# Values, first queries and the last heads' exponentials of a four-layer attention kernel, moved and reshaped

## The chip, the cores and the metric

The kernel runs on one core of one Trainium2 chip. The time is the device time of one execution in microseconds, from the first to the last instruction with what lies around it. TensorE (PE in the profile) multiplies matrices, VectorE (DVE), ScalarE (ACT) and GpSimd (POOL) work on tiles, SyncE (SP) issues transfers. ACT and GpSimd issue transfers too, each from a queue of its own.

## The reference

Four layers, each an attention over 2048 tokens of 128 features, multiplied by a gate and added to the input. Only layers 0 and 3 have 16 heads of 8 features; they share the code that is changed.

```python
xn = _layernorm(x, axis=-1)
q, k, v = xn @ Wq + bq, xn @ Wk + bk, xn @ Wv + bv   # layer 0: 16 heads of 8
scores = jnp.einsum('bhtd,bhsd->bhts', q, k) * scale
attn = jax.nn.softmax(scores, axis=-1)               # layer 3: causal, with rope, no biases
out = jnp.einsum('bhts,bhsd->bhtd', attn, v)
s = out.transpose(0, 2, 1, 3).reshape(B, T, C) @ Wo + bo
h = ((xn @ weight) @ aux_weight1) @ aux_weight2      # layer 0's feed-forward
x = x + s * silu(tanh(h + bias))
```

## The kernel before

Each layer is a few stages; a stage ends with a barrier of all five engines, for which every engine first drains its own queue. Layer 0 has a stage of projections (`head_projections`, L290) and one of heads (`attention_heads`, L533); so has layer 3.

The projections make the queries and keys in eight steps of 128 x 512, each split into three bf16 parts (high and middle by ScalarE, L399 and L411, the rest and the low part by VectorE, L453 and L463), so that a bf16 product of stacked parts is as good as one in float32. SP stores head 0's 8 rows of each part to DRAM (L334, `first_stored`). When the queries' rows are there, GpSimd loads head 0's query stacks from DRAM (L342, `first_queries`): for each of two halves of the 128 partitions, one load of two copies of 24 rows (192 KB) and one of 8 rows (32 KB). In layer 3 the values are also made in this stage (TensorE L375, copied by ScalarE L417).

The heads stage begins with head 0's keys: SP loads the half for the scores (L670, `first_loaded`), GpSimd the half for the maxima (L742, `first_by_pool`), three loads each (two of 96 KB, three copies of 8 rows, and one of 32 KB). SP then stores the other 15 heads' rows of all six parts (L673, six transfers of 480 KB), waits for them, and loads the stacks of head 1 (L677, ten loads) and so on through the heads, in buffers that three heads share in turn.

For each head TensorE fills the two pairs of banks of `pM` with scores (L779), of which VectorE takes the row maxima (L914 in layer 0, L922 and L925 in layer 3). The negated maxima go through DRAM as three more rows of the query stack. Then the scores less their maxima are made anew, 512 columns at a time, in a ring of four PSUM banks `pS` (L803), ScalarE takes exponentials into `probs` (L888), and TensorE sums them with the values (L819, four products a unit of 128 keys, accumulated in `pO`). The maxima run about one and a half heads ahead of the scores; TensorE's program interleaves them in an order fixed when it is written. In head 15, the last, no maxima are left to fill.

In layer 0 the heads stage also carries a feed of sixteen steps (`FirstFeedForward`, L967, `STEPS`): four each for the three products of the feed-forward (L989, L996) and for the attention's values. The last two kinds are four products of 128 columns, each with a bias product of its own (L996, L997). They use the ring `pS` before the scores need it. Six steps stand ahead of the first fill, the other ten between fills. GpSimd's first use of the values (`take_v`, L699) waits for the whole feed.

What sets the start of the stage is this: head 0's first fill waits for the first loads (`first_by_pool` counts the queries and GpSimd's keys, seven loads), and head 0's scores for SP's three keys.

## Time and profile before

| | us |
|---|---|
| three runs | 1927.03, 1927.70, 1927.84 |
| median | 1927.7 |
| profiled execution | 1926.05 |
| its span, first to last instruction | 1924.3 |
| mean granted TensorE clock, share of 2.4 GHz | 0.922 |
| TensorE busy | 1642.4 (85%) |
| VectorE busy | 1424.2 (74%) |
| ScalarE busy | 1109.3 (58%) |
| GpSimd busy | 345.9 (18%) |

The profile is of one execution. The span is the time from the first to the last instruction; 1.75 us of the execution's time lie around it. Layer 0's heads stage runs from 42 to 733 us, layer 3's projections end at 1426 and its heads stage follows to about 1850. A share of busy time is a mean over stages that have different limits, so that the places that change are read by themselves.

### The profile page before, as it was taken

What the parts mean: (1) busy time and instruction counts of PE and PEld (TensorE: products, weight loads), DVE (VectorE), ACT (ScalarE), POOL (GpSimd) and SP (SyncE); (2) the same over time, 40 slices, a digit from 0 to 9 for tenths busy, and PEclk for the clock granted to TensorE, in tenths of its full rate; (3) what the DMA queues carried; (4) which work ended last, traced back from release to release, by engine and by line L of the source; (5) the groups of instructions that cost most, each with busy time, mean ns of one, the idle gap of its engine ahead of it and who ended that gap; (6) DMA issues with size and microseconds to landing.
All of it is one profiled execution on the core that took longest, in us unless ns stands there. A gap on an engine that the chain in (4) does not pass through costs nothing. (4 is left out here: it accounts for less than half of the span.)

```text
span 1924.3 us, 28631 instructions
## 1 busy us (share of the span) xinstructions
PE 1642.4 (85%) x9625; PEld 643.9 (33%) x9625; DVE 1424.2 (74%) x2695; ACT 1109.3 (58%) x2259; POOL 345.9 (18%) x642
## 2 busy tenths in 40 slices
PE   3899999999999985789996787677358999899987
PEld 1422222222222214334445444576221222222246
DVE  4889999999999915855556234723778999999825
ACT  3268888888888882322222433235123777777754
POOL 2003000100010000000001444532021333322233
PEclk8889999999999997899996999789566999999989
DMA  3211111111111021063214378634321111111132
GB/s 97 73 45 58 56 46 64 65 56 47 54 55 35 3 48 69 0 119 95 93 49 173 109 238 309 217 88 113 146 85 42 50 50 50 48 45 56 36 83 70
DMA packets 77997, 155.63 MB, mean 81 GB/s; under 512 B 18192, under 2 KB 35472, under 8 KB 74156
## 3 DMA queue, kind: packets, MB, share of 16 engines
q1 hardware_dynamic: 63894, 124.71, 20.6%
q0 software_dynamic: 13872, 29.00, 5.1%
q8 instruction: 78, 1.28, 0.3%
q14 instruction: 67, 0.55, 0.1%
q10 hardware_dynamic: 86, 0.09, 0.0%
HBM read 104.33 MB, written 48.89 MB: 80 GB/s over the span
## 5 line engine op out<-in xcount | busy, mean ns | idle before, releaser
L888 ACT ACTIVATE heads_probs<-heads_pS 128x512 f32<-128x512 f32 (+3 forms) x1664 | 819.4, 578 | 168.8 <-PE heads_pS L803 161.1
L914 DVE TENSOR_REDUCE heads_run_max<-heads_pM 128x1 f32<-128x1024 f32 x512 | 601.0, 1218 | 30.8 <-PE heads_pM L779 22.2
L819 PE MATMUL heads_pO<-heads_probs,heads_vh 128*32 128x512 f32 (+2 forms) x3328 | 445.1, 582 | 0.8 <-ACT heads_probs L888 0.7
L779 PE MATMUL heads_pM<-heads_ks,heads_qs 56*128 56x512 bf16 (+3 forms) x1040 | 315.7, 378 | 28.8 <-DVE heads_run_max L925 8.5
L803 PE MATMUL heads_pS<-heads_qs,heads_ks 59*128 59x512 bf16 (+3 forms) x1040 | 292.6, 368 | 0.8 <-ACT heads_probs L888 0.8
L925 DVE TENSOR_REDUCE heads_run_max<-heads_pM 128x1 f32<-128x512 f32 x384 | 246.5, 683 | 7.1 <-PE heads_pM L779 7.1
L779 PE MATMUL heads_pM<-heads_k_first,heads_q_first 56*128 56x512 bf16 x624 | 193.4, 387 | 26.2 <-DMA heads_k_first<-k_parts_dram 10.7
L803 PE MATMUL heads_pS<-heads_q_first,heads_k_first 59*128 59x512 bf16 x624 | 178.8, 376 | 4.6 <-ACT heads_probs L888 4.6
L803 PEld LDWEIGHTS heads_pS<-heads_qs,heads_ks 59*128 59x128 bf16 x1040 | 76.8, 93 | 267.5 <-ACT heads_probs L888 230.0
L1653 DVE TENSOR_REDUCE second_row_max<-second_banks 128x1 f32<-128x2048 f32 (+15 forms) x16 | 20.6, 1290 | 156.3 <-PE second_banks L1611 125.8
L922 DVE CUSTOM_DVE_ANT_0 heads_masked_out<-heads_pM,heads_mask_end 128x128 bf16<-128x128 f32 (+3 forms) x256 | 121.2, 486 | 18.6 <-PE heads_pM L779 15.9
L719 POOL TENSOR_SCALAR_AFFINE_SELECT heads_probs<-heads_probs 128x128 f32<-128x128 f32 x256 | 72.7, 291 | 271.9 <-ACT heads_probs L888 267.1
L1441 ACT ACTIVATE top_act_gate<-top_pG 128x512 f32<-128x512 f32 x68 | 40.6, 597 | 137.0 <-PE top_pU L1397 137.0
L779 PEld LDWEIGHTS heads_pM<-heads_ks,heads_qs 56*128 56x128 bf16 x1040 | 67.4, 94 | 153.2 <-DVE heads_run_max L914 70.9
L803 PEld LDWEIGHTS heads_pS<-heads_q_first,heads_k_first 59*128 59x128 bf16 x624 | 46.7, 94 | 173.9 <-ACT heads_probs L888 152.6
L1475 DVE TENSOR_TENSOR top_hidden<-top_act_gate,top_pU 128x512 f32<-128x512 f32 x68 | 46.7, 686 | 76.1 <-ACT top_act_gate L1441 76.1
L2152 POOL DMA_INDIRECT k_x_slots_dram<-k_xn,k_place_i x32 | 31.5, 984 | 388.2 <-DVE k_place_i L2021 360.4
L819 PEld LDWEIGHTS heads_pO<-heads_probs,heads_vh 128*32 128x32 f32 x3328 | 65.9, 108 | 99.7 <-issue 79.4
L615 POOL CAST heads_max_parts<-heads_neg_max 128x16 bf16<-128x16 f32 x16 | 3.2, 197 | 428.0 <-DVE heads_neg_max L931 428.0
L779 PEld LDWEIGHTS heads_pM<-heads_k_first,heads_q_first 56*128 56x128 bf16 x624 | 41.6, 94 | 111.9 <-DVE heads_run_max L914 46.1
L1396 PE MATMUL top_pG<-k_xnT,k_gate 128*128 128x512 f32 x128 | 66.3, 600 | 4.2 <-PEq L67 4.2
L1899 PE MATMUL second_banks<-second_w,second_hT 128*96 128x128 f32 x384 | 54.9, 290 | 15.0 <-ACT second_hT L1950 8.4
(386 smaller groups left out, 2002.5 us busy)
## 6 DMA issues: line engine op xcount, KB each, us to landing
top_weights<-k_comb_dram SPq DMA_DIRECT2D x128, 128.0 KB, 3.0
second_w<-in_L_W_dram SPq DMA_DIRECT2D x12, 1024.0 KB, 9.5
k_hid_slots_dram<-k_zeros SPq DMA_DIRECT2D x8, 1152.0 KB, 4.4
k_h_slots_dram<-second_work SPq DMA_DIRECT2D x48, 192.0 KB
second_work<-k_hid_slots_dram SPq DMA_DIRECT2D x48, 192.0 KB
heads_qs<-k_parts_dram SPq DMA_DIRECT2D x40, 192.0 KB
heads_ks<-k_parts_dram SPq DMA_DIRECT2D x80, 96.0 KB
k_parts_dram<-heads_part SPq DMA_DIRECT2D x12, 480.0 KB, 5.7
```

The costliest lines, as they stand in the source:

```text
L719: pool.affine_select(probs[u % 2][:, at:at + P], probs[u % 2][:, at:at + P], [[1, P]], ALU.is_ge, 0.0, base=0, channel_multiplier=-1)\
L779: mm = pe.matmul(pM[:, bank_of(c, j, k), 0:w], qs[c % ROUND][rows, i * P:(i + 1) * P], ks[c % ROUND][rows, b * BLK:b * BLK + w], start=Tru ...
L803: pe.matmul(pS[:, slot, 0:c1 - c0], ks[c % ROUND][rows, u * P:(u + 1) * P], qs[c % ROUND][rows, c0:c1], start=True, stop=True).then_inc(sc ...
L819: mm = pe.matmul(pO[k * 32:k * 32 + VW, o:BLK], vh[c][:, t, at:at + VW], probs[u % 2][:, k * BLK + o:(k + 1) * BLK], start=first_chunk[u] ...
L888: act.activation(probs[u % 2][:, k * BLK + c0 - b * BLK:(k + 1) * BLK], pS[:, slot, 0:c1 - c0], ACT.Exp)\
L914: dve.reduce_max(run_max[:, i, blocks[0][0] // 2:blocks[0][0] // 2 + 1], both.rearrange("p k c -> p (k c)"), AX.X).then_inc(taken, 2)
L922: dve.tensor_tensor_reduce(masked_out[:, i % TPB, 0:w], pM[:, bank, 0:w], mask_end[:, BLK - w:BLK], 1.0, LOWEST, ALU.add, ALU.max, run_max ...
L925: dve.reduce_max(run_max[:, i, b:b + 1], pM[:, bank, 0:w], AX.X).then_inc(taken, 1)
L1396: pe.matmul(pG[:, m % 2, :], gw, x, start=True, stop=True)
L1441: act.activation(act_gate[:, m % 2, :], pG[:, m % 2, :], ACT.Silu).then_inc(gated, 1)
L1475: mix = dve.tensor_tensor(hidden[:, m % 2, :], act_gate[:, m % 2, :], pU[:, m % 2, :], ALU.mult)
L1899: pe.matmul(pY[0:R, n % 2, 0:D], hT[:, n % 2, f, :], w[:, e, f * D:(f + 1) * D], start=(f == 0), stop=False)
```

## The change

Three parts.

The values of layer 0 are made at the end of its projections. TensorE adds, after its eight steps, four blocks: one bias product 512 wide and four value products 128 wide, into `pv`, which has four banks in layer 0 now. ScalarE copies blocks 0 and 1 to `K.v` and VectorE blocks 2 and 3, each after its last part. The feed has twelve steps, and its last four have one bias product 512 wide instead of four of 128. GpSimd no longer waits for the feed before `take_v`.

The first queries are issued by ScalarE's queue at the start of the heads stage, in both layers, and no longer by GpSimd in the projections. They count on `first_loaded`, seven loads now, and `first_by_pool` has three. SP waits for all seven before it stores the other heads' rows.

In the last head two chunks of scores go to two neighbouring banks (three such pairs, taken from `pM` and `pS`), and one exponential takes both, 1024 columns. In layer 0 that is 32 exponentials and not 64, in layer 3 24 and not 40. TensorE is four chunks of scores ahead of the sums there.

```diff
@@ head_projections
-        pv = S.ps("pv", [P, 2, BLK])
+        pv = S.ps("pv", [P, 2 if rope else NB, BLK])
...
             pool.memset(K.first_k[HALF // 2:HALF, :], 1.0).then_inc(ones_in, 1)
-            pool.wait_ge(first_stored[0], 16 * PARTS)
-            for dst, src in first_queries(K):
-                pool.dma_start(dst, src).then_inc(K.first_by_pool[bool(rope)], 16)
...
+            for c in range(0 if rope else NB):
+                pe.matmul(pv[:, c, :], K.ident[:, :], bv.unsqueeze(1).broadcast_to([P, TPB, D]), start=True, stop=False)
+                for t in range(TPB):
+                    mm = pe.matmul(pv[:, c, t * P:(t + 1) * P], K.xnT[:, (c * TPB + t) * P:(c * TPB + t + 1) * P], wv,
+                                   start=False, stop=t == TPB - 1)
+                mm.then_inc(vproj, 1)
...
-            if rope:
-                for c in range(NB):
-                    act.wait_ge(vproj, c + 1)
-                    act.activation(*v_block(c), ACT.Copy).then_inc(vkept, 1)
+            for c in range(NB if rope else NB // 2):
+                act.wait_ge(vproj, c + 1)
+                act.activation(*v_block(c), ACT.Copy).then_inc(vkept, 1)
...
+            for c in range(0 if rope else NB // 2, 0 if rope else NB):
+                dve.wait_ge(vproj, c + 1)
+                dve.tensor_copy(*v_block(c)).then_inc(v_taken, 1)
@@ attention_heads
-        LOADS, FIRST_LOADS, FIRST_BY_POOL = 10, len(PRODUCTS), 4 + len(PRODUCTS)
+        LOADS, FIRST_LOADS, FIRST_BY_POOL = 10, 4 + len(PRODUCTS), len(PRODUCTS)
...
+        LAST = HEADS - 1
+        WIDE = [(pM, 0), (pS, 0), (pS, 2)] if causal else [(pM, 0), (pM, 2), (pS, 0)]
+        AHEAD = 4
...
             for dst, src in first_keys(K, 0):
                 sp.dma_start(dst, src).then_inc(K.first_loaded[causal], 16)
+            sp.wait_ge(K.first_loaded[causal], 16 * FIRST_LOADS)
             for w in range(2):
                 for a in range(PARTS):
                     sp.dma_start(K.parts[w][1:, a, :, :], K.parts_made[w][a][HD:, :]).then_inc(others_stored, 16)
...
-            if feed:
-                pool.wait_ge(feed.ffn_kept, feed.STEPS)
             take_v(0, 0)
...
+            def score_last(p, c, n):
...
+                if n % 2 == 0:
+                    if n >= 2 * len(WIDE):
+                        pe.wait_ge(exped, EVENTS * LAST + n - 2 * len(WIDE) + 3)
+                    elif WIDE[n // 2][0] is pS:
+                        pe.wait_ge(exped, EVENTS * LAST + 1)
...
+            def last_head():
+
+                for n in range(0, NC, 2):
+                    u, k = chunks[n][:2]
+                    if not causal and n == 2:
+                        keep_sums(LAST - 1)
+                    act.wait_ge(scored, EVENTS * LAST + n + 3)
+                    if k == 0:
+                        act.wait_ge(used, NU * LAST + u + 1)
+                    whole = [(offset(n), 2 * BLK)] if offset(n + 1) == 0 else [(offset(n), BLK), (BLK + offset(n + 1), 2 * BLK)]
+                    for c0, c1 in whole:
+                        act.activation(probs[u % 2][:, k * BLK + c0:k * BLK + c1], wide_banks(n)[:, c0:c1], ACT.Exp)\
+                           .then_inc(exped, 2 // len(whole))
...
+            act.wait_ge(K.first_stored[causal][0], 16 * PARTS)
+            for dst, src in first_queries(K):
+                act.dma_start(dst, src).then_inc(K.first_loaded[causal], 16)
             if feed:
                 feed.act_all(act)
@@ FirstFeedForward
-    STEPS = 4 * NB
+    STEPS = 3 * NB
...
+            pe.matmul(self.ring[:, m % ring, :], K.ident[:, :], K.row["L0_ffn_bias"].unsqueeze(1).broadcast_to([P, TPB, D]),
+                      start=True, stop=False)
```

SP at the start of layer 0's heads: `k_first` is the stack of head 0's keys, `parts0` and `parts1` the rows of queries and keys, `qs1` head 1's query stack. Before:

```order
17 L670 DMA heads0_k_first<-k_parts1_dram 24x1x2048 [waits first_stored0_k]
18 L670 DMA heads0_k_first<-k_parts1_dram 24x1x2048
19 L670 DMA heads0_k_first<-k_parts1_dram 8x2048
20 L673 DMA k_parts0_dram<-heads0_part00 15x8x2048
21 L673 DMA k_parts0_dram<-heads0_part01 15x8x2048
```

And now:

```order
18 L685 DMA heads0_k_first<-k_parts1_dram 24x1x2048
19 L685 DMA heads0_k_first<-k_parts1_dram 8x2048
20 L689 DMA k_parts0_dram<-heads0_part00 15x8x2048 [waits first_loaded0]
21 L689 DMA k_parts0_dram<-heads0_part01 15x8x2048
22 L689 DMA k_parts0_dram<-heads0_part02 15x8x2048
```

The order is the same; a wait for `first_loaded` stands ahead of the first of the six stores, and with it ahead of everything behind that on SP.

ScalarE at the same place; `probs` takes the feed's copies. Before:

```order
18 L411 ACTIVATE heads0_part11<-proj0_rest,k_narrow 128x512 [waits proj0_r1] x2
19 L64 UNCONDITIONAL_BRANCH
20 L864 UNCONDITIONAL_BRANCH [waits barrier_Pool_Activation_PE_DVE_SP_release]
21 L1007 ACTIVATE heads0_probs0<-heads0_pS 128x512 [waits heads0_ffn] x4
22 L1007 ACTIVATE heads0_probs1<-heads0_pS 128x512 [waits heads0_ffn] x4
```

And now:

```order
19 L419 ACTIVATE k_v<-proj0_pv 128x512 [waits proj0_vproj] x2
20 L64 UNCONDITIONAL_BRANCH
21 L896 UNCONDITIONAL_BRANCH [waits barrier_Pool_Activation_PE_DVE_SP_release]
22 L942 DMA heads0_q_first<-k_parts0_dram 48x1x2048 [waits first_stored0_q]
23 L942 DMA heads0_q_first<-k_parts0_dram 8x2048
24 L942 DMA heads0_q_first<-k_parts0_dram 48x1x2048
25 L942 DMA heads0_q_first<-k_parts0_dram 8x2048
26 L1058 ACTIVATE heads0_probs0<-heads0_pS 128x512 [waits proj0_v_taken] x4
```

Two copies of values have come in ahead of the barrier, and the four loads of the first queries ahead of the feed's copies. (The last row's wait is printed under a name that the semaphore's number has in the stage before; it is the feed's.)

ScalarE at the end of layer 0's heads stage: `probs` takes the exponentials, `ot` the sums of a head. Before:

```order
84 L888 ACTIVATE heads_probs<-heads_pS 128x512 x52
85 L869 ACTIVATE heads_max_rows<-heads_pS 48x128
86 L888 ACTIVATE heads_probs<-heads_pS 128x512 x12
87 L874 ACTIVATE heads_ot<-heads_pO 128x512
88 L888 ACTIVATE heads_probs<-heads_pS 128x512 x61
89 L874 ACTIVATE heads_ot<-heads_pO 128x512
```

And now:

```order
89 L901 ACTIVATE heads_max_rows<-heads_pS 48x128
90 L937 ACTIVATE heads_probs<-heads_pS 128x512 x9
91 L919 ACTIVATE heads_probs<-heads_pM 128x1024
92 L906 ACTIVATE heads_ot<-heads_pO 128x512
93 L919 ACTIVATE heads_probs<-heads_pM 128x1024
94 L919 ACTIVATE heads_probs<-heads_pS 128x1024
95 L919 ACTIVATE heads_probs<-heads_pM 128x1024 x2
```

The 64 exponentials of the last head are 32 of twice the width, from pairs of banks in `pM` and `pS` in turn; those of the heads before stay as they were.

## Rows read from the trace of the kernel before

**Rows 1.** The page: busy time, share of the span and instructions of each engine.
```profile
PE 1642.4 (85%) x9625; PEld 643.9 (33%) x9625; DVE 1424.2 (74%) x2695; ACT 1109.3 (58%) x2259; POOL 345.9 (18%) x642
```

**Rows 2.** Timeline, layer 0's switch: start, us, engine, line, tiles, count, [idle before].
```profile
33.87 1.62 DVE L463 SCALAR_TENSOR_TENSOR heads_part<-proj_rest,k_narrow,heads_part 128x512 bf16<-128x512 f32 x2
27.70 2.38 PE L355 MATMUL proj_pq<-k_xnT,k_squares 128*128 128x512 f32 x4 [0.16 <-DVE proj_rest L453]
32.91 2.56 POOL L342 DMA_DIRECT2D heads_q_first<-k_parts_dram  x4 [21.51 <-DMA k_parts_dram<-heads_part]
42.33 5.39 PE L989 MATMUL heads_pS<-k_xnT,k_squares 128*128 128x512 f32 x8 [12.24 <-PEq L67]
```

**Rows 3.** Windows, that switch: engines' busy time (instructions), granted clock, DMA share, GB/s.
```profile
35.60:42.30 6.70, 0.00 (x0) 0.00 (x1) 0.00 (x0) 0.00 (x0) 0.00 (x0) 0.50 0.25 72
```

**Rows 4.** Timeline, VectorE, the switch from the loads to the projections.
```profile
9.65 3.19 DVE L147 BATCH_NORM_STATS2 k_stats<-k_x 128x6 f32<-128x128 f32 x16 [0.73 <-PEq L67]
```

**Rows 5.** Timeline, TensorE, layer 0's heads: a fill, a feed product, a fill.
```profile
49.37 1.03 PE L779 MATMUL heads_pM<-heads_k_first,heads_q_first 56*128 56x512 bf16 x4
67.08 0.49 PE L996 MATMUL heads_pS<-k_squares,k_xnT 128*128 128x128 f32 x2
69.06 1.03 PE L779 MATMUL heads_pM<-heads_k_first,heads_q_first 56*128 56x512 bf16 x4
```

**Rows 6.** Timeline, VectorE, maxima of layer 0's head 0.
```profile
57.98 2.36 DVE L914 TENSOR_REDUCE heads_run_max<-heads_pM 128x1 f32<-128x1024 f32 x2 [0.83 <-PE heads_pM L779]
78.62 14.28 DVE L914 TENSOR_REDUCE heads_run_max<-heads_pM 128x1 f32<-128x1024 f32 x12 [0.59 <-PE heads_pM L779]
```

**Rows 7.** Timeline, SyncE and GpSimd, transfers issued in layers 0 and 3.
```profile
56.91 1.18 SPq L677 DMA_DIRECT2D heads_qs<-k_parts_dram  x2
1411.29 2.45 POOL L342 DMA_DIRECT2D heads_q_first<-k_parts_dram  x4 [37.23 <-DMA k_parts_dram<-heads_part]
1426.94 2.10 SPq L670 DMA_DIRECT2D heads_k_first<-k_parts_dram  x3
1429.09 7.93 SPq L673 DMA_DIRECT2D k_parts_dram<-heads_part  x6
1441.88 1.18 SPq L677 DMA_DIRECT2D heads_qs<-k_parts_dram  x2
```

**Rows 8.** Timeline, layer 3: first fills of head 0 and 1, and VectorE.
```profile
1434.68 1.79 PE L779 MATMUL heads_pM<-heads_k_first,heads_q_first 56*128 56x128 bf16 x6 [9.19 <-DMA heads_k_first<-k_parts_dram]
1458.88 0.49 PE L779 MATMUL heads_pM<-heads_ks,heads_qs 56*128 56x128 bf16 x2 [4.03 <-DMA heads_ks<-k_parts_dram]
1459.20 0.29 DVE L922 CUSTOM_DVE_ANT_0 heads_masked_out<-heads_pM,heads_mask_end 128x128 bf16<-128x128 f32 x1 [2.12 <-PE heads_pM L779]
```

**Rows 9.** Windows, layer 3, while head 1's stacks land.
```profile
1450.00:1458.40 8.40, 4.59 (x10) 0.80 (x8) 6.91 (x19) 0.00 (x0) 0.00 (x0) 0.50 0.13 55
```

**Rows 10.** Timeline, a unit of layer 0's last head: ScalarE, then TensorE.
```profile
721.23 2.06 ACT L888 ACTIVATE heads_probs<-heads_pS 128x512 f32<-128x512 f32 x4 [0.33 <-PE heads_pS L803]
720.80 0.82 PE L803 MATMUL heads_pS<-heads_q_first,heads_k_first 59*128 59x512 bf16 x3
721.88 0.39 PE L803 MATMUL heads_pS<-heads_q_first,heads_k_first 59*128 59x512 bf16 x1 [0.26 <-ACT heads_probs L888]
722.20 1.06 PE L819 MATMUL heads_pO<-heads_probs,heads_vh 128*32 128x512 f32 x8
```

**Rows 11.** Groups by line and form: ScalarE's exponentials, total, mean ns.
```profile
L888 ACT ACTIVATE heads_probs<-heads_pS 128x512 f32<-128x512 f32 x1472 | 770.2, 603 | 125.0 <-PE heads_pS L803 123.3
L1302 ACT ACTIVATE rowsum_probs<-rowsum_pS,rowsum_neg 128x512 f32<-128x512 f32 x1 | 0.7, 687 | 2.1 <-DVE rowsum_neg L1322 2.1
L1302 ACT ACTIVATE rowsum_probs<-rowsum_pS,rowsum_neg 128x1024 f32<-128x1024 f32 x1 | 1.1, 1114 | 2.1 <-DVE rowsum_neg L1322 2.1
```

**Rows 12.** Layer 3's last head: TensorE's timeline; the diagonal's masks, from the page.
```profile
1842.52 1.06 PE L819 MATMUL heads_pO<-heads_probs,heads_vh 128*32 128x256 f32 x8
L719 POOL TENSOR_SCALAR_AFFINE_SELECT heads_probs<-heads_probs 128x128 f32<-128x128 f32 x256 | 72.7, 291 | 271.9 <-ACT heads_probs L888 267.1
```

More of the change, by code:

```diff
@@ L287, in dve_step, with head_projections @@
             dve.tensor_copy(K.tile_expert[:, :], self.expert[:, :])
-def head_projections(nc, K, layer, wq, wk, wv=None, bq=None, bk=None, rope=None, first=(), loads=()):
+def head_projections(nc, K, layer, wq, wk, wv, bv=None, bq=None, bk=None, rope=None, first=(), loads=()):
     with Stage(nc, f"proj{layer}") as S:
@@ L313, in head_projections @@
         routing = Top1Routing(nc, K, S, pv[:, 0, :], pv[:, 1, :]) if rope else None
[L314 removed]
+        ones_in, v_taken = S.sem("ones_in"), S.sem("v_taken")
         ROUTE_AT, PLACES_AT = (0, 1, 2, 5, 6, 6, 7, 8), 5
@@ L804, in score_chunk @@
                           start=True, stop=True).then_inc(scored, 1)
+            def score_last(p, c, n):
+                _, _, u, _, c0, c1, _ = chunks[n]
+                if n == 0:
+                    pe.wait_ge(rows_in, 16 * PARTS * HEADS)
+                    pe.wait_ge(taken, BLOCKS * HEADS)
+                if n % 2 == 0:
[3 more added lines that the diff above has]
+                        pe.wait_ge(exped, EVENTS * LAST + 1)
+                rows = slice(0, STK + PARTS)
+                out = wide_banks(n)[:, n % 2 * BLK + offset(n):(n % 2 + 1) * BLK]
+                pe.matmul(out, ks[c % ROUND][rows, u * P:(u + 1) * P], qs[c % ROUND][rows, c0:c1], start=True, stop=True)\
+                  .then_inc(scored, 1)
             def sum_unit(p, c, u):
@@ L826, in one_head @@
                     sum_unit(p, c, u)
-                    new = [(c + n // NC, n % NC) for n in range(first_chunk[u + 1] + RING, first_chunk[u + 2] + RING)]
+                    last = ROUND * p + c == LAST
+                    new = [(c + n // NC, n % NC) for n in range(first_chunk[u + 1] + (AHEAD if last and u > 0 else RING),
+                                                                first_chunk[u + 2] + (AHEAD if last else RING))]
                     new = [(d, n) for d, n in new if exists(p, d)]
@@ L842, in one_head @@
                                 turn(p, c + 1, (EVENTS * (ROUND * p + c) + TURN_AT + 1, (EVENTS * (ROUND * p + c) + TURN_AT + 1) % RING))
-                            score_chunk(p, d, n)
+                            (score_last if ROUND * p + d == LAST else score_chunk)(p, d, n)
             AT_ONCE = 6
```

26 lines of the change are left out of this document (13 added, 13 removed).

## The prediction

> **What bounds the kernel now.** I read the page's busy line first, then the timeline at the places where this change puts or takes work, then the windows and the transfers of those places. The busy line [rows 1] names TensorE, at 85% of the span, but that average hides the three places at stake here, each with a limit of its own.
>
> The switch from layer 0's projections to its heads: VectorE's last part ends at 35.5 us (33.87 + 1.62), TensorE's last product at 30.1 (27.70 + 2.38), and the next stage starts only at 42.3 [rows 2]. Between 35.6 and 42.3 no compute engine is busy, DMA is 0.25 and the granted clock is 0.50, the lower of its levels, 1.2 GHz [rows 3]. A switch that waits for nothing costs 0.73 [rows 4]. The only instructions left in that gap are the transfers of the first queries, which GpSimd issued from 32.91 to 35.47 [rows 2]; I read the gap as the barrier waiting until GpSimd's queue is drained.
>
> The starts of the heads: head 0's first fill is at 49.37 in layer 0 [rows 5] and at 1434.68 in layer 3, waiting for the first keys [rows 8]. In layer 3 SP's chain then decides: six stores of the other heads' rows, issued from 1429.09; ten loads of head 1's stacks, issued from 1441.88 when those stores have landed [rows 7]; and TensorE, idle 4.03, starts head 1 on them at 1458.88, VectorE having been idle 2.12 [rows 8]. That chain has no slack. In layer 0 it has: its loads start at 56.91 and the same 17 us later (about 74) nobody asks for them, as VectorE has head 0's maxima to do until 92.9 (78.62 + 14.28) [rows 6, 7].
>
> The last heads: in layer 0 a unit of 16 lasts 2.39 (2.06 of ScalarE and an idle 0.33), and TensorE waits 0.26 in it for ScalarE [rows 10]. In layer 3 TensorE goes from scores to sums without a pause: its rows there have no bracket, that is, no idle time ahead [rows 12].
>
> **The change part by part.**
>
> *Values in the projections.* TensorE gets four blocks after 30.08, each of one 512-wide product and four 128-wide ones. A feed step of today, eight 128-wide products, lasts 1.98 (67.08 to 69.06) [rows 5], so four are at most 1.0; two 512-wide ones lasted 2.38 in the projections [rows 2], so one is 0.85 to 1.2. A block is 1.8 to 2.2; I take 1.85, since TensorE would here run without a pause at the clock of those rows. Four are 7.4, TensorE ends at 37.5, VectorE's copy of the last block adds 0.7 (the nearest row has two 512-wide passes in 1.62 [rows 2]), the switch 0.73 [rows 4]: the heads start at 38.9 and not 42.3, a gain of 3.4. Bounds: 38.6 to 40.3, and 42.0 if the gap was not GpSimd's queue.
>
> In the fill phase the feed's eight steps of small products make VectorE wait 0.83 once and 0.59 seven times [rows 6] (the first and the last of eight). Four of them go: -2.4. The other four lose three of their products each but stay near the cost of a fill; I count nothing for it, 0 to -2.
>
> *First queries by ScalarE's queue, and SP's new wait.* Two loads of 192 KB and two of 32 KB are now issued after the switch, in both layers; in layer 3 they were issued at 1411.29 and so long done [rows 7]. ScalarE's four issues (about 0.6 each, as SP's: 1.18 for two [rows 7]) lie ahead of its copies of the feed, which may come half a microsecond later; the wait for the same loads hides that. What is not hidden is the landing. Call L the time from the start of the stage until all seven first loads are in: head 0's fill waits for it, and now SP does too, with the six stores and the ten loads queued behind that wait.
>
> L is on no row. The nearest is the ten loads of head 1, of the same shapes: from issue to use 17.0 us (1441.88 to 1458.88) [rows 7, 8]. The window tells why: from 1450 to 1458.4 the DMA share is 0.13 of 16, two engines, at 55 GB/s [rows 9]. Fourteen engines stand idle while two work off the rest: the transfers were given few engines, and the same ones each time. A large query load moves 48 rows of 4 KB, two copies of 24; a large key load three times 8; the small ones 8 rows. If a load of two copies goes to two engines, one of three to three, one of eight to eight, always from the same engine on, then the ten loads put on that engine 2 x 24 rows and 2 x 1 of queries, 4 x 8 and 2 x 1 of keys: 84 rows in 17.0 us. The first loads put there 2 x 24 + 2 x 1 = 50 by ScalarE's queue and 2 x 8 + 1 = 17 by SP's (GpSimd takes the other three key loads): 67 rows, L = 17.0 x 67 / 84 = 13.6. If ScalarE's transfers are on other engines than SP's, 50 rows: 10.1. If each transfer has engines of its own, 24 rows are 4.9 by the same rate, and the third and longest load is issued 1.3 later: about 8 with 2 us for issue and landing. The upper end, with a wait of two queues for each other, I put at 15.5. I take 13.6: SP's rows show a fixed choice that does not avoid busy engines, and ScalarE's queue is of the same kind.
>
> The Trainium skill, "DMA: Bandwidth & Descriptors", says the same of the choice ("Why a DMA increments its semaphore by 16 and not by 1": a hardware queue uses the lowest-numbered k engines, k dividing the slowest dimension of both sides) and that SP and ScalarE each own one ring on each of the same 16 engines ("Queues, rings and completion order"). It speaks against this part of the change, since GpSimd's queue by that section takes its engines in turn. By it L is 13.6 and the sum as below; by a choice that spreads the transfers it is that of rival 1 or 2. The two engines of rows 9 agree; that ScalarE's queue shares them is shown by no row here.
>
> Layer 0: first fill at 38.9 + 13.6 = 52.5 instead of 49.37, +3.1; TensorE is then idle some 6 us before it and, as in the gap of rows 3, at the lower clock, for which I add 0.5. Layer 3: 1426.94 + 13.6 = 1440.5; the stores took 12.8 from first issue to the next instruction (1429.09 to 1441.88) [rows 7], in company with the keys; alone I put them at 11.8 (11 to 12.8); stacks 17.0: 1469.3 instead of 1458.88, +10.4. Head 0's maxima end 5.8 later than now and are covered by that. Per microsecond of L both layers move by one each.
>
> *Last heads 1024 wide.* A 512-wide exponential is 603 ns; the same function with a sum costs 687 at 512 and 1114 at 1024 [rows 11], so 1024 is 603 + 427 = 1030. Four in a row last 2.06, so each overlaps its forerunner by 0.117; two wide ones then take 1.83 a unit. TensorE's unit: eight sum records 1.00 (the sum before starts a unit of 2.39 ahead of 722.20, at 719.81, and the next scores at 720.80), four scores 0.97 (three are 0.82 and one is 0.39, so each further one 0.215) [rows 10]: 1.97 is the bound in place of 2.39. Some 14.5 of 16 units gain 0.42: -6.1. If scores of pairs wait as single ones do, -4; if the ring of three pairs also hides the sum's start, -7.5. In layer 3 TensorE is already the bound [rows 12], so nothing is won; the mask of the diagonal (0.29 [rows 12]) must wait for a whole wide exponential in the last units: +0.4 (0 to +1).
>
> The Trainium skill, "ScalarE: Activation LUTs", section "What ACT_TABLE_LOAD costs", gives 186 ns + 0.833 ns a column: an estimate of 1039 for 1024, and 612 at 512 against the 603 of the trace. By it the wide unit is still under TensorE's.
>
> **Sum**, against the profiled execution (1926.05): layer 0's start +3.1 + 0.5 - 2.4, its last head -6.1, layer 3's start +10.4, its last head +0.4: +5.9, so 1932.0 there. The median of the runs shown is 1927.7, 1.6 above the profiled one; the prediction in those terms is 1933.6.
>
> **The rivals.**
> 1. ScalarE's transfers share no engine with SP's. For it: both queues have idle engines beside them [rows 9]. Against: SP's own transfers do not seek them. L = 10.1: both starts 3.5 earlier, and without the clock's 0.5: +5.9 - 7.5 = -1.6, 1926.1, no change.
> 2. The first loads do not pile up at all, and the new wait pays: L = 8, as nothing else is then on the engines while today six stores start 2 us after the keys [rows 7]. Both starts 5.6 earlier than in the sum: +5.9 - 11.2 - 0.5 = -5.8, 1921.9, faster. The sum is nothing at an L near 10.8 and passes 0.2% on the fast side below about 9.
> 3. The gap at 42.3 has another cause than GpSimd's queue (the stores of SP landing late, say) and stays: the change does not do what it says there. Against: it is nine times the other switch [rows 3, 4]. Layer 0 then starts 3.1 to 3.4 later: 1936.9.
>
> **How the numbers follow.** The forecast 0.57, its own range 1930 to 1937.5 (L from 12 to 15.5, the last head from -4 to -7.5); rival 1 0.20, rival 2 0.14, rival 3 0.09. A measurement of this kernel tells 0.2%, 3.9 us, from no change: faster is below 1923.8, slower above 1931.6. The forecast gives 0.48 slower and 0.09 same; rival 1 0.14 same, 0.04 faster, 0.02 slower; rival 2 0.12 faster, 0.02 same; rival 3 0.08 slower, 0.01 same. Together slower 0.58, same 0.26, faster 0.16. The range 1922 to 1940 leaves out the lower half of rival 2 and the tails.
>
> **What would show it.** Right: in layer 0 the next stage at about 39, a first fill near 52.5 that waits for a DMA of the queries, in layer 3 SP's stores issued 13 to 14 us after the stage's start and head 1's first fill near 1469 less the shift of layer 0; wide exponentials of about 1.03 and units of 1.97 with TensorE never waiting for ScalarE. Wrong: stores issued 10 us after the start or sooner; a layer-0 gap of 6 us; wide units that still last 2.3; or a wait in layer 3 for anything but the stacks. The forecast falls if L is below 11, because it enters twice.

## The result, and the profile after

The changed kernel takes 1944.1 us (median of 10 runs, 1935.5 to 1951.6) against 1927.8 for the kernel before on the same chip (10 runs, 1925.6 to 1931.4): a ratio of 1.008, interval 1.0059 to 1.0102. It is slower by about 16 us; 1933.6 was forecast, and the time lies above the range. The profiled execution took 1945.8; its span is 1944.1, 19.8 more than that of before.

Timeline of the kernel after, layer 0's switch and first fill (start, us, engine, line, tiles, count, [idle before]; to be read beside [rows 2] and [rows 5]):

```profile
29.45 1.02 PE L368 MATMUL proj_pv<-k_rows_of,k_ident 128*128 128x512 f32 x2
30.31 1.05 PE L370 MATMUL proj_pv<-k_squares,k_xnT 128*128 128x128 f32 x8
38.12 2.10 SPq L685 DMA_DIRECT2D heads_k_first<-k_parts_dram  x3
38.13 2.80 ACTq L942 DMA_DIRECT2D heads_q_first<-k_parts_dram  x4
53.24 7.47 SPq L689 DMA_DIRECT2D k_parts_dram<-heads_part  x6
53.31 1.86 PE L793 MATMUL heads_pM<-heads_k_first,heads_q_first 56*128 56x512 bf16 x4 [8.84 <-DMA heads_q_first<-k_parts_dram]
```

The four value blocks begin 1.75 apart (29.45 and 31.20 the first two) and the heads' stage starts at 38.1 instead of 42.3: the gap of [rows 3] is gone. But the first loads land 15.1 us after the start (38.1 to 53.2; SP's stores, which wait for all seven, leave at that moment), and the four products of the first fill last 1.86 where they lasted 1.03 [rows 5]. That is the first sign of what was missed. VectorE's maxima of head 0, timeline of the kernel after (beside [rows 6]):

```profile
54.43 2.36 DVE L966 TENSOR_REDUCE heads_run_max<-heads_pM 128x1 f32<-128x1024 f32 x2 [16.06 <-PE heads_pM L793]
58.24 2.35 DVE L966 TENSOR_REDUCE heads_run_max<-heads_pM 128x1 f32<-128x1024 f32 x2 [1.46 <-PE heads_pM L793]
67.59 2.35 DVE L966 TENSOR_REDUCE heads_run_max<-heads_pM 128x1 f32<-128x1024 f32 x2 [3.17 <-PE heads_pM L793]
102.50 0.22 DVE L983 TENSOR_REDUCE heads_neg_max<-heads_run_max 128x16 f32<-128x64 f32 x1
```

Windows of the kernel after over the same stretch (length, busy time of PE, PEld, DVE, ACT, POOL with instructions, granted clock, DMA share, GB/s):

```profile
44.00:48.00 4.00, 0.47 (x2) 0.00 (x0) 0.00 (x0) 0.85 (x2) 2.32 (x8) 1.00 0.15 60
48.00:52.00 4.00, 0.00 (x0) 0.00 (x0) 0.00 (x0) 0.00 (x0) 0.00 (x0) 0.50 0.13 53
60.00:64.00 4.00, 4.00 (x8) 1.17 (x7) 2.54 (x3) 0.60 (x1) 0.00 (x0) 0.50 0.87 323
68.00:72.00 4.00, 4.00 (x12) 2.50 (x12) 1.94 (x2) 0.00 (x0) 0.00 (x0) 0.52 0.25 86
72.00:76.00 4.00, 4.00 (x20) 2.07 (x20) 2.78 (x3) 1.19 (x2) 0.00 (x0) 1.00 0.17 69
```

While TensorE waits for the queries its granted clock falls from 1.00 to 0.50, that is from 2.4 to 1.2 GHz, and it stays there until near 72 us (the window from 68 to 72 has 0.52, the next 1.00) although TensorE then works without a pause (4.00 of 4.00 at 60 to 64). At half speed the fills cannot keep up with VectorE, which waits 1.46 to 3.17 us where it had waited 0.59 to 0.83 [rows 6]. Head 0's maxima end at 102.5 instead of 92.9: +9.6. Of this 3.9 is the first fill (53.31 for 49.37), and 5.6 the time from fill to maxima (49.2 for 43.6), where -2.4 had been forecast for the shorter feed.

The clock was at 0.50 in the kernel before as well when the stage began, after the gap of [rows 3]. There it was back before the first fill, while TensorE made the feed's 512-wide products. Windows of the kernel before:

```profile
42.30:45.30 3.00, 2.97 (x4) 1.44 (x5) 0.17 (x2) 0.60 (x1) 2.48 (x4) 0.50 0.09 26
46.30:49.30 3.00, 3.00 (x8) 1.11 (x6) 0.00 (x0) 2.13 (x4) 2.88 (x5) 1.00 0.89 299
```

So there the low clock lay ahead of the fills; in the kernel after it lies on them.

Timeline of the kernel after, two units of layer 0's last head, first ScalarE, then TensorE (beside [rows 10]):

```profile
718.90 1.94 ACT L919 ACTIVATE heads_probs<-heads_pM 128x1024 f32<-128x1024 f32 x2
720.87 1.03 ACT L919 ACTIVATE heads_probs<-heads_pS 128x1024 f32<-128x1024 f32 x1
719.18 1.06 PE L849 MATMUL heads_pO<-heads_probs,heads_vh 128*32 128x512 f32 x8
721.14 1.07 PE L849 MATMUL heads_pO<-heads_probs,heads_vh 128*32 128x512 f32 x8
```

A wide exponential lasts 1.03, and a unit 1.96 (719.18 to 721.14), with no idle time noted on TensorE: TensorE is the bound, as forecast (1.97). The last head gains 5.9, and the layer ends +2.5 late (VectorE's reciprocal of the last head's sums at 728.54, before at 726.03).

Layer 3's start in the kernel after, SP's transfers and TensorE's fills of head 0 and head 1 (beside [rows 7] and [rows 8]):

```profile
1426.68 2.14 SPq L685 DMA_DIRECT2D heads_k_first<-k_parts_dram  x3
1440.48 7.49 SPq L689 DMA_DIRECT2D k_parts_dram<-heads_part  x6
1452.41 1.18 SPq L693 DMA_DIRECT2D heads_qs<-k_parts_dram  x2
1440.56 1.79 PE L793 MATMUL heads_pM<-heads_k_first,heads_q_first 56*128 56x128 bf16 x6 [15.31 <-DMA heads_q_first<-k_parts_dram]
1468.98 0.50 PE L793 MATMUL heads_pM<-heads_ks,heads_qs 56*128 56x128 bf16 x2 [8.26 <-DMA heads_ks<-k_parts_dram]
```

Three links, each a wait for the one before: loads 13.8, stores 11.9, stacks 16.6. Head 1 begins 42.3 us after the stage's start; before it was 31.9 (1458.88 less 1426.94): +10.4. By the second head's maxima it is +11.9; into head 1 the granted clock is 0.50 for longer (1469 to 1488, and 1.00 in the window from 1489) than before (1459 to 1472, and 1.00 from 1473). At the stage's end two sums wait for the mask of a wide exponential, 0.35 and 0.32; the first of them:

```profile
1865.77 1.06 PE L849 MATMUL heads_pO<-heads_probs,heads_vh 128*32 128x512 f32 x8 [0.35 <-POOL heads_probs L735]
```

Added up: +2.5 in layer 0, +11.9 at layer 3's start, +0.4 in its last head, 14.8 us or a ratio of 1.0077. The profiled execution's other 5 us lie elsewhere: layers 1 and 2 and layer 3's projections took 2.8 less than before, and the middle of layer 3 took 7.7 more. In it two heads waited for their loads, and the granted clock fell at both (0.53 from 1570 to 1575):

```profile
1570.75 0.28 PE L793 MATMUL heads_pM<-heads_ks,heads_qs 56*128 56x128 bf16 x1 [1.82 <-DMA heads_ks<-k_parts_dram]
1672.08 0.23 PE L793 MATMUL heads_pM<-heads_k_first,heads_q_first 56*128 56x128 bf16 x1 [2.52 <-DMA heads_k_first<-k_parts_dram]
```

Whether those two belong to the change had to be tested as well.

### The profile page after: what moved, and what is told of

The parts are those of the page before. It is cut to its first block and busy times, and to the rows that moved or that the text cites. A ratio compares the mean times of both kernels' runs of the same rounds, so it can differ in the third digit from the quotient of the medians.

```text
span 1944.1 us, 28508 instructions
## 1 busy us (share of the span) xinstructions
PE 1655.2 (85%) x9577; PEld 639.5 (33%) x9577; DVE 1426.7 (73%) x2697; ACT 1104.8 (57%) x2209; POOL 342.0 (18%) x634
## 5 line engine op out<-in xcount | busy, mean ns | idle before, releaser
L937 ACT ACTIVATE heads_probs<-heads_pS 128x512 f32<-128x512 f32 (+2 forms) x1560 | 769.0, 577 | 169.0 <-PE heads_pS L817 161.6
L793 PE MATMUL heads_pM<-heads_k_first,heads_q_first 56*128 56x512 bf16 x624 | 201.4, 401 | 42.7 <-DMA heads_q_first<-k_parts_dram 24.1
L817 PE MATMUL heads_pS<-heads_q_first,heads_k_first 59*128 59x512 bf16 (+3 forms) x520 | 152.2, 383 | 0.3 <-ACT heads_probs L937 0.3
L793 PEld LDWEIGHTS heads_pM<-heads_k_first,heads_q_first 56*128 56x128 bf16 x624 | 42.1, 96 | 137.2 <-DVE heads_run_max L966 54.6
L817 PEld LDWEIGHTS heads_pS<-heads_q_first,heads_k_first 59*128 59x128 bf16 x520 | 39.2, 95 | 138.2 <-ACT heads_probs L937 116.2
L1452 PE MATMUL top_pY<-top_hidden,k_down 128*128 128x512 f32 x128 | 65.8, 595 | 1.6 <-DVE top_hidden L1528 1.6
```

The source lines that it names most:

```text
L793: mm = pe.matmul(pM[:, bank_of(c, j, k), 0:w], qs[c % ROUND][rows, i * P:(i + 1) * P], ks[c % ROUND][rows, b * BLK:b * BLK + w], start=Tru ...
L817: pe.matmul(pS[:, slot, 0:c1 - c0], ks[c % ROUND][rows, u * P:(u + 1) * P], qs[c % ROUND][rows, c0:c1], start=True, stop=True).then_inc(sc ...
L937: act.activation(probs[u % 2][:, k * BLK + c0 - b * BLK:(k + 1) * BLK], pS[:, slot, 0:c1 - c0], ACT.Exp)\
L1452: pe.matmul(pY[:, b % 2, :], w, hidden[:, m % 2, :], start=(n == 0), stop=(n == L1_J)).then_inc(downed, 1)
```

## The experiments

**The parts apart.** The second part alone, put into the kernel before, and the first and third without it.

```diff
 # e1, in the kernel before: GpSimd's four query loads taken out of the projections, the counts of the
 # waits as in the kernel after, and
+            sp.wait_ge(K.first_loaded[causal], 16 * FIRST_LOADS)      # SP, after the first keys
...
+            act.wait_ge(K.first_stored[causal][0], 16 * PARTS)        # ScalarE, ahead of the feed
+            for dst, src in first_queries(K):
+                act.dma_start(dst, src).then_inc(K.first_loaded[causal], 16)
 # e2 and e13, in the kernel after: the same lines taken out, GpSimd's loads put back
```

> The kernel before with the second part alone: first queries by ScalarE's queue, SP's wait ahead of the other heads' stores; values and exponentials as before. Theory A (the queries' late landing and SP's wait carry the whole loss): layer 0 starts at 36.3 instead of 42.3, the first loads land 15 us later at 51.4, TensorE idles and runs the ten interleaved feed steps at 1.2 GHz, head 0's maxima end 8 to 11 us later than before; layer 3's head 1 starts 11 to 12 us later; 1945 to 1955. The stalls of some 3 us in the middle of layer 3 appear here too if the late start causes them. Rival B (the values' blocks or the wide exponentials carry part of the loss): 1938 or less here, no stalls in the middle of layer 3.

> The changed kernel without its second part: the first queries again by GpSimd in the projections, no wait of SP. Theory A: layer 0's heads start again at about 42 (the value blocks end at 37.4 and are hidden), feed stalls 2.4 less, last head 5.9 less, layer 3 as before: about 1919 to 1921, with the spread of the kernel before. Rival B: 1926 or more, or stalls in the middle of layer 3 that are not in the kernel before.

> The kernel with values in the projections and wide last heads but the first queries as before, once more, on another chip and with more rounds. Its profile showed layer 0's end 8.1 us earlier and layer 2's stage 7 us longer than in the kernel before's profile. If that was chance: layer 2's stage between 356 and 362, ratio 0.995 to 0.997. Rival I (an earlier layer 0 is given back in layer 2): layer 2's stage 364 or more again, ratio 0.998 to 1.000.

The queries alone: 1953.3 against 1931.9, 1.0117 (1.0088 to 1.0146). Its timeline in layers 0 and 3:

```profile
52.49 7.50 SPq L671 DMA_DIRECT2D k_parts_dram<-heads_part  x6
1480.58 0.50 PE L777 MATMUL heads_pM<-heads_ks,heads_qs 56*128 56x128 bf16 x2 [7.97 <-DMA heads_ks<-k_parts_dram]
```

The stage starts at 37.4, so the loads took 15 us here too; layer 0 ends 11.3 late, and head 1 of layer 3 starts 42.1 after its stage's start (1438.53), +10.1. The two make 21.4, the medians differ by 21.3. That they agree so well is in part luck: the profiled execution took 26.9 more than that of before, with two late heads in the middle of layer 3 (2.07 and 3.27).

Without them: 0.9988 (0.9967 to 1.0009), 1930.0 where 1919 to 1921 had been expected, and repeated on another chip 0.9975 (0.9951 to 0.9999). In both profiles layer 0 ends earlier, by 8.2 and 9.4, where the terms of the forecast for these two parts give 8.5 (2.4 and 6.1). The stage starts at 41.8 and 42.4: with the queries back in GpSimd's queue the gap is back, so it was that queue; the same loads from SP's queue leave no such gap (e4, 38.7). Layer 0 gains, but only a part of it shows at the end: 2 to 3 us in the medians. In the two profiles layer 2, which no edit touches, was 7.2 and 4.7 longer than in the profile of before, and layer 3's heads stage 4.2 and 7.4. Whether a shorter layer 0 is given back there is not decided: in the repeat layer 2 took 362.4, between the two expectations.

**Chance, or the change?** The kernel before, profiled again.

> The kernel before, unchanged, profiled once more. If the stalls in the middle of layer 3 and the length of layer 2's stage (357.7 us in the first profile, 356 to 365 in the others) are chance and not the change: layer 2's stage differs by some us from 357.7 and one or more heads of layer 3 start over 1 us late here too. If they belong to the change: layer 2's stage within 1 us of 357.7 and no such late head.

Its layer 2 took 360.2 where the first profile had 357.7. The late head that was expected did not show: head 1 of layer 3 waited 3.65 for its stacks, where it had waited 4.03 [rows 8], and the longest wait behind that was 0.94 (0.89 in the first profile). Over the fifteen profiles of this study layer 2's length goes from 356.6 to 367.1 in no order that follows the edits. So a longer layer 2 comes without the change. Heads late by 1.6 to 2.7 us stand also in e2 and e13, which lack the late start (2.33 and 1.62), and in e7 and e12, whose layer 3 is that of before (2.01 and 2.71), but in neither profile of the kernel before. The late start is not needed for them; what brings them stays open. It leaves some 5 us in any one profile that no edit explains.

**Is it the clock?** Ten products that nobody reads, between the feed's first six and the first fill, keep TensorE at work while the queries land.

```diff
+            for _ in range(10 if feed else 0):
+                pe.matmul(pM[:, 0, :], K.ident[:, :], K.xnT[:, 0:BLK], start=True, stop=True)
             pe.wait_ge(preset, 1)
```

> The changed kernel with ten extra 512-wide float32 products by TensorE between the feed's first six steps and head 0's first fill in layer 0; their output is overwritten by the fill. They fill the idle time in which TensorE waits for the first queries. Theory A (the low clock after the idle wait, not the wait itself, is the larger part of layer 0's loss): the first fill stays at 53 to 54, the granted clock is 1.0 from there, VectorE's stalls between fills fall from about 10 us to 2.6, and head 0's maxima end at 95 to 97 instead of 102.5. Rival E (the late landing alone counts, the stalls come from the feed's new form): maxima still end at 101 or later.

Timeline of this kernel, TensorE and VectorE:

```profile
43.79 8.75 PE L881 MATMUL heads_pM<-k_xnT,k_ident 128*128 128x512 f32 x20
52.51 1.02 PE L793 MATMUL heads_pM<-heads_k_first,heads_q_first 56*128 56x512 bf16 x4
61.07 2.36 DVE L968 TENSOR_REDUCE heads_run_max<-heads_pM 128x1 f32<-128x1024 f32 x2 [0.80 <-PE heads_pM L793]
93.78 0.22 DVE L985 TENSOR_REDUCE heads_neg_max<-heads_run_max 128x16 f32<-128x64 f32 x1
```

One of its windows, to be set beside the same one of the kernel after:

```profile
60.00:64.00 4.00, 4.00 (x22) 2.19 (x21) 2.65 (x4) 1.19 (x2) 0.00 (x0) 1.00 0.75 287
```

The clock stays at 1.00, the fill takes 1.02 again, and head 0's maxima end at 93.8 and not 102.5. Of these 8.7 us 0.8 is the earlier first fill (52.51 for 53.31) and 7.9 the clock: from fill to maxima 41.3 us instead of 49.2. That is 2.3 below the 43.6 of before: the -2.4 forecast for the feed is there once the clock is. The other profiles agree. With the shorter feed, first fill to maxima takes 41.3 in all four in which the clock is at 1.00 from the first fill on (e2, e5, e12, e13), and 46.1 to 49.2 in the seven in which it fell, so that the price is 4.8 to 7.9; with the old feed it takes 43.4 to 43.6 (before, e8, e9), and 51.5 where it fell (e1). The layer ends 5.7 early; the run took 1936.8 against 1933.0 (one run), so layer 3's loss is still in it.

**SP's wait, or the late queries?** The wait alone, taken out of the kernel after.

```diff
-            sp.wait_ge(K.first_loaded[causal], 16 * FIRST_LOADS)
```

> The changed kernel without SP's wait for the first loads, in both layers: the six stores go out 2 us after the stage's start, beside the first loads. Theory A (the wait costs layer 3 its whole length): layer 3's stores are done as before, head 1 starts 2 to 4 us later than in the kernel before instead of 11.6; layer 0's first loads land some us later than 15; 1934 to 1941. Rival C (the wait pays, since without it the stores delay the first loads as much): 1944 or more.

Measured: 1.0065 (1.004 to 1.009), 1944.2, above the 1934 to 1941 of theory A. Timeline of layer 3, SP and TensorE:

```profile
1431.68 7.72 SPq L688 DMA_DIRECT2D k_parts_dram<-heads_part  x6
1450.65 1.18 SPq L692 DMA_DIRECT2D heads_qs<-k_parts_dram  x2
1445.80 1.80 PE L792 MATMUL heads_pM<-heads_k_first,heads_q_first 56*128 56x128 bf16 x6 [17.70 <-DMA heads_q_first<-k_parts_dram]
1467.50 0.50 PE L792 MATMUL heads_pM<-heads_ks,heads_qs 56*128 56x128 bf16 x2 [1.53 <-DMA heads_ks<-k_parts_dram]
```

The stores now leave 2.2 us after the stage's start (1429.53), but stores and first loads share the engines: the loads land after 16.3 us (13.8 with the wait), the stores after 19.0 (11.9 alone). Head 1 starts 38.0 after the stage's start, 4.3 sooner than with the wait and 6.0 later than before. So of the 10.4 the wait is 4.3, and 6.0 is that the queries are loaded in this stage at all and not in the one before.

**Who should load the queries?** By SP in the projections; the keys by GpSimd; and ScalarE's loads in layer 0 alone, the queries of the maxima first.

```diff
 # e4: in the kernel after, SP's program of the projections, between the stores of queries and keys
+                if w == 0:
+                    sp.wait_ge(first_stored[0], 16 * PARTS)
+                    for dst, src in first_queries(K):
+                        sp.dma_start(dst, src).then_inc(K.first_loaded[bool(rope)], 16)
...
 # e6: SP's three key loads go to GpSimd, after its own three
+            for dst, src in first_keys(K, 0):
+                pool.dma_start(dst, src).then_inc(K.first_by_pool[causal], 16)
...
 # e7: layer 3 as before (GpSimd, no wait of SP, 512-wide last head); in layer 0 ScalarE issues
 #     the two loads that the maxima read ahead of the other two, and TensorE waits for those two
+                for dst, src in queries[2:]:
+                    act.dma_start(dst, src).then_inc(max_queries, 16)
```

> The changed kernel with the first queries issued by SP in the projections, right behind the queries' three stores, and no wait of SP in the heads. Theory A: layer 0's stage starts at 38 to 39.5, the first fill about 7 us behind it with TensorE busy with the feed until then and the clock high, feed stalls 2.6, last head 5.9 less; layer 3's starts as before: 1914 to 1919. Rival D (the loads that SP queues ahead of the keys' stores delay these): layer 0 starts after 41 and nothing is won there, 1919 to 1923.

> The changed kernel with all of head 0's keys loaded by GpSimd's queue, so that ScalarE's four query loads are alone on the hardware queues at the stage's start; SP still waits for all loads. Theory A (ScalarE's and SP's loads pile up on one engine: 67 rows there took 15.1 us): 50 rows take 15.1 x 50 / 67 = 11.3, first fill of layer 0 at 49.4 to 50.5 and SP's stores in layer 3 about 11.3 after the stage's start. Rival F (the queues do not share engines, ScalarE's loads alone take 15): first fill unchanged at 53.

> A candidate: values in the projections and the wide last head in layer 0 as changed; in layer 0 ScalarE's queue loads the half of the queries that the maxima need first, and the first fill waits for that half alone (the other half is waited for ahead of the scores); SP does not wait; layer 3 is wholly as in the kernel before (queries by GpSimd in the projections, last head 512 wide). Theory A: stage at 38.1, first loads of the maxima 8 to 10 us later, first fill at 46 to 48 with the clock kept high, head 0's maxima 4 to 6 us earlier than before, last head 5.9 less, layer 3 as before: 10 to 12 us less than the kernel before on the same chip, ratio 0.994 to 0.996. Rival G (the stores of SP that now go out beside them delay the first loads as much): first fill at 51 or later, ratio 0.998 or more.

By SP: 1.0013 (0.9998 to 1.0029). The stores of the keys, issued behind the query loads, seem to wait for these on the same engines, and SP issues the first key loads only here, though the stage starts at 38.7:

```profile
44.11 1.95 SPq L689 DMA_DIRECT2D heads_k_first<-k_parts_dram  x3
```

The first fill is at 52.15 after an idle 8.07, the clock falls again, head 0's maxima are +6.3; layer 3's head 1 starts 31.4 after its stage's start (31.9 before). The keys by GpSimd: 13.6 us from the start to the landing, where 11.3 was expected if only SP's rows pile up and 15.1 if nothing changed. It lies between and settles nothing, as GpSimd's queue had more to load in the same time; one run, 1944.1 against 1933.0. The maxima first: 0.9989 (0.997 to 1.0008), first fill at 51.38 after an idle 6.42; without SP's wait in front of the stores these were on the engines together with the loads. In all three the idle wait was over 6 us and the clock went.

What e6 left open, whether ScalarE's loads share engines with SP's, the trace of the kernel after tells. Transfers by queue, with packets, MB and share of 16 engines; q10 is ScalarE's (it moves 0.46 MB in the wait, the 448 KB of the queries), q1 SP's. From 47 to 49 us:

```profile
q10 hardware_dynamic: 16, 0.05, 6.1%
q1 hardware_dynamic: 14, 0.05, 6.0%
```

From 50 to 52 us, when SP's loads are done:

```profile
q10 hardware_dynamic: 26, 0.11, 12.9%
```

With GpSimd's 0.4% in the first stretch the sum stays at two engines of 16 (12.5%), and ScalarE's share doubles when SP's is gone: the two queues divide the same engines. The trace does not name the engines; that is read from the sum.

**Fewer rows on one engine.** A large query load is two copies of 24 rows from one source, and while such loads land the share is that of two engines [rows 9]. Written as two loads of 24 rows it can go to more.

```diff
-    yield 0, 2 * PARTS * HD, K.parts[0][h].rearrange("a d t -> (a d) t").unsqueeze(0).broadcast_to([2, PARTS * HD, T])
+    for copy in range(2):
+        yield copy * PARTS * HD, (copy + 1) * PARTS * HD, K.parts[0][h].rearrange("a d t -> (a d) t")
```

It is put into the kernel before (e9), into e7 with SP's wait restored in layer 0 (e10), and into the kernel after (e11).

> The kernel before with one thing changed: each large query load (two copies of 24 rows) is two loads of 24 rows. Theory A (a load is spread over as many engines as its slowest dimension lets it, always from the same engine on, so that a load of two copies is on two engines): the two loads of 24 rows go to twelve engines, two rows each; head 1's ten loads become twelve with 44 rows on the fullest engine instead of 84, 17.0 us become 8 to 11; layer 3's head 1 no longer waits (2.1 us less), no head in the middle of layer 3 starts late: 2 to 8 us less than the kernel before on the same chip. Rival H (the loads are bound by something else than one engine's rows, or SP's extra issues cost as much): stacks still 15 us or more, ratio 0.999 to 1.003.

> The candidate again (values in the projections, wide last head in layer 0, the maxima's queries first by ScalarE's queue, layer 3 as before) with the query loads split into loads of 24 rows, and SP waiting in layer 0 for the maxima's loads ahead of the six stores, where its chain has slack. Theory A: maxima's loads land 6 to 8 us after the stage's start, first fill at 45 to 47 with the clock still high, head 0's maxima 5 to 7 us earlier than in the kernel before, 11 to 13 us less at layer 0's end, layer 3 2 us less and without late heads: ratio 0.991 to 0.994. Rival H: first fill at 50 or later, ratio 0.997 or more.

> The changed kernel with one thing changed: the query loads split into loads of 24 rows, six by ScalarE's queue. Theory A: 27 rows instead of 67 on the fullest engine, the seven (now nine) first loads land 7 to 9 us after the stage's start instead of 15.1 and 13.8; layer 0's first fill at 45 to 47 with a high clock, head 0's maxima 4 to 7 us earlier than in the kernel before; layer 3's head 1 starts 0 to 2 us later than before, since its stacks are faster too: 8 to 12 us less than the kernel before, ratio 0.994 to 0.996. Rival H: landing still over 12 us, ratio 1.004 or more.

Measured: 1.0022 (0.9993 to 1.0051), 1.0024 (1.0001 to 1.0047), 1.0019 (0.9996 to 1.0042), where 0.991 to 0.996 or, for e9, a gain of 2 to 8 us had been expected. The first fill of e9 on the timeline:

```profile
47.63 1.02 PE L780 MATMUL heads_pM<-heads_k_first,heads_q_first 56*128 56x512 bf16 x4 [1.25 <-DMA heads_k_first<-k_parts_dram]
```

That of e10, and a window after it:

```profile
48.69 1.28 PE L804 MATMUL heads_pM<-heads_k_first,heads_q_first 56*128 56x512 bf16 x4 [3.27 <-issue]
```

```profile
52.00:56.00 4.00, 4.00 (x7) 0.95 (x8) 2.36 (x2) 0.76 (x2) 0.00 (x0) 0.50 0.91 323
```

That of e11, with SP's stores ahead of it:

```profile
47.43 7.51 SPq L690 DMA_DIRECT2D k_parts_dram<-heads_part  x6
47.72 1.84 PE L794 MATMUL heads_pM<-heads_k_first,heads_q_first 56*128 56x512 bf16 x4 [3.51 <-DMA heads_k_first<-k_parts_dram]
```

In e11 the first loads take 9.5 us (37.89 to 47.43) and not 15.1: the queries' rows did pile up on few engines. By the Trainium skill, "DMA: Bandwidth & Descriptors", "Why a DMA increments its semaphore by 16 and not by 1", a transfer goes to the largest number of engines up to 16 that divides the slowest dimension of both sides: an estimate of twelve for 24 rows, so that the fullest engine has 27 rows (four loads by two, two of the small ones, 17 of the keys) and not the prediction's 67. The trace agrees on the direction; by this estimate 40 rows less saved 5.6 us, 0.14 a row, where 17.0 us over 84 rows gave 0.20, so L is not in proportion to that count.

The clock: with an idle 1.25 it stayed at 1.00 (e9, fill 1.02), with 3.27 and 3.51 it fell (e10 and e11, head 0's maxima +4.2 and +1.6).

What the starts gain the loop gives back. TensorE's waits in layer 3 from 1440 to 1850 (total, times, longest), in the kernel before, where the 4.0 is head 1's [rows 8]:

```profile
PE heads_pM L779 <- DMA heads_ks<-k_parts_dram: 6.4, 5, 4.0
PE heads_pM L779 <- DMA heads_k_first<-k_parts_dram: 1.5, 3, 0.9
```

In e9, where head 1 no longer waits:

```profile
PE heads_pM L780 <- DMA heads_ks<-k_parts_dram: 6.7, 6, 1.8
PE heads_pM L780 <- DMA heads_k_first<-k_parts_dram: 5.9, 5, 1.7
```

And in e11:

```profile
PE heads_pM L794 <- DMA heads_ks<-k_parts_dram: 10.7, 8, 2.1
PE heads_pM L794 <- DMA heads_k_first<-k_parts_dram: 6.1, 5, 1.7
```

Behind head 1 these waits were 3.9 us in all and are 12.6 in e9. Each head has twelve loads to issue instead of ten, on SP's queue, and their issue spreads over 13.7 us of a head's 24 where it took 11.6 (e9 and before, both near 1540). From head 1 to the last head e9 loses 7 us, e10 9 and e11 14. With the split for head 0 alone, in the kernel put together below, it is 3, most of it one late head.

**Put together.** The last kernel takes from each run what paid: values and wide exponentials in layer 0; layer 3 as before; in layer 0 ScalarE loads the queries, those of the maxima first, with the split for head 0 alone; SP's stores wait for what head 0's maxima read; and four products without a reader fill what is left of the wait.

```diff
-        for row, end, src in query_loads(K, 0):
+        for row, end, src in ((0, 24, whole), (24, 48, whole), (48, STK, K.parts[0][0, 0])):
...
+            if not causal:
+                sp.wait_ge(max_queries, 16 * 3)
+                sp.wait_ge(K.first_by_pool[0], 16 * FIRST_BY_POOL)
...
+            for _ in range(4 if feed else 0):
+                pe.matmul(pM[:, 0, :], K.ident[:, :], K.xnT[:, 0:BLK], start=True, stop=True)
```

> A candidate: values in the projections and the wide last head in layer 0; layer 3 wholly as in the kernel before; in layer 0 ScalarE's queue loads head 0's queries in loads of 24 rows, the maxima's half first, SP waits for these ahead of its six stores, and TensorE runs four extra products, overwritten later, while it waits. Theory A (late landing and low clock carry the loss in layer 0): first fill at 47.5 to 49.5 at full clock, VectorE's stalls between fills 2.5, head 0's maxima 2 to 4 us earlier than before, layer 0's end 8 to 10 us earlier, layer 3 unchanged: ratio 0.994 to 0.997. Rival I (the kernel gives gains of layer 0 back in layers 2 and 3): 8 to 10 us earlier at layer 0's end, ratio 0.998 or more.

1924.1 us (12 runs) against 1931.6 (23 runs): 0.9964 (0.9942 to 0.9986), faster than the kernel before on the same chip, and so than the changed one with its 1.008. Its timeline:

```profile
45.70 3.60 PE L892 MATMUL heads_pM<-k_xnT,k_ident 128*128 128x512 f32 x8
49.23 1.03 PE L804 MATMUL heads_pM<-heads_k_first,heads_q_first 56*128 56x512 bf16 x4
90.55 0.22 DVE L1002 TENSOR_REDUCE heads_neg_max<-heads_run_max 128x16 f32<-128x64 f32 x1
1649.96 0.23 PE L804 MATMUL heads_pM<-heads_k_first,heads_q_first 56*128 56x128 bf16 x1 [2.71 <-DMA heads_k_first<-k_parts_dram]
```

The fill is at 49.2 at full clock, head 0's maxima 2.4 before those of the kernel before, the layer's end 9.1 before it; one head of layer 3 is late even here.

## Why the prediction was wrong, point by point

The sum was +5.9; the account above has +14.8 by the same terms.

- *Values in the projections*: held, with a little more gained than its bounds allowed. The stage starts at 38.1 (38.9 forecast, 38.6 to 40.3), a block is 1.75 (1.85). Rival 3 is out: the gap was GpSimd's queue, since it returns with the queries there (e2, e13).
- *The landing, L*: the rows pile up on few engines (e11) that the two queues share (47 to 52 us above), and rivals 1 (10.1) and 2 (8) are out. The size was 13.8 in layer 3 and 15.1 in layer 0 for 13.6; the first fill at 53.3 for 52.5 is 0.8 of the miss. That L goes in proportion to rows, on which 13.6 rests, does not hold (e11, by the rows estimated there).
- *The clock*: this is the step that failed. "TensorE is then idle some 6 us before it and, as in the gap of rows 3, at the lower clock, for which I add 0.5." The idle time was seen and the fall too, but the 0.5 has no working behind it, and it prices the clock as if it returned with the first fills. It stayed at 0.50 for 18 us after the first fill, and VectorE waited for fills again and again in that time: 7.9 us (e5). The gap of [rows 3] was no model for it: there the clock was back before the first fill. [rows 9] was nearer, 0.50 some 15 us after layer 3's first fill. It also took the feed's -2.4 away: that term is right with the clock kept (e5: -2.3) and +5.6 without.
- *Last heads*: held. Units of 1.96 for 1.97, -5.9 for -6.1; in layer 3 +0.4 for +0.4.
- *Layer 3's start*: held. Loads 13.8, stores 11.9, stacks 16.6 for 13.6, 11.8, 17.0; +10.4 for +10.4, and 1.5 more by the second head's maxima, which was not in the sum (the clock again, as far as the windows there tell).
- *The range*: its upper end went to L of 15.5 and left the clock at 0.5 in every case; no rival was made of it, though [rows 3] shows the half clock after an idle TensorE. With the 7.9 us measured here as the upper bound, the range would have reached past 1944.

From the forecast to the account: 5.9, +0.8 for the first fill, +7.4 for the clock beyond 0.5, +0.1 for the feed, -1.0 for the rest of layer 0, +1.5 in layer 3: 14.7, the account's 14.8 but for rounding. The medians differ by 16.3, with an interval from 11 to 20.

## What to carry to other kernels

Moving a load from a stage with slack to the start of the stage that reads it costs its whole landing wherever a chain starts there, and again for everything queued behind a wait for it. An idle wait of TensorE is to be priced with the time at half clock that follows it, read from how long the fills after it stay slow; products without a reader can be cheaper than the wait. A load that is shorter in one place can be an issue too many in a loop that has no slack on its queue.

## What the runs showed of the hardware that was not expected

- TensorE's granted clock falls in a wait and comes back late: idle 8.84 us, then 0.50 from 48 until near 72, with TensorE's records busy in nearly all of it from 53.3. After the gap of the kernel before it was back by 46.3, with the feed's 512-wide products since 42.3. It fell too around idle times of 3.27 and 3.51, and not after 1.25 or where products filled the wait (e5, e12).
- The Trainium skill, "TensorE: Matmul & The Clock Gate", "What's actually happening", has 1.2 and 2.4 GHz as the two states of this clock; the windows between the changes show 0.50 and 1.00 and agree.
- Why the clock stayed low so long while the fills (of 56 rows) ran, and came back sooner in the feed, was not tried.
- Loads and stores on the same engines stretch each other: with SP's wait 13.8 and 11.9 us, without it 16.3 and 19.0 (e3).
